# The order of loads and stores in one DMA queue: a vision tower with deformable sampling

## The diff under test

Loads are taken out of the body of the pair and put into a function of their own. While pair p is handled, each chunk's step first waits until TensorE has turned that chunk, loads the same buffer for pair p + 1, and then waits for the copies and stores the chunk. The first pair of image 0 is loaded ahead of the loop; the last pair of an image loads the first pair of the next.

```diff
-            def turn_pair(image, jj, free=True):
+            def load_chunk(image, jj, i):
+                src = x[image, :, :, :].rearrange("(h p) r w -> p h (r w)", h=CH)
+                sp.dma_start(xin[i][:], src[:, :, bass.ds((jj * 2 + i) * CPX, CPX)]).then_inc(x_loaded[i], 16)
+
+            def turn_pair(image, jj, then):
 
                 pair = image * NPAIR + jj
                 for i in range(2):
-                    if free:
-                        sp.wait_ge(rows_turned, pair * 4 + 2 * i - 2)
-                    src = x[image, :, :, :].rearrange("(h p) r w -> p h (r w)", h=CH)
-                    sp.dma_start(xin[i][:], src[:, :, bass.ds((jj * 2 + i) * CPX, CPX)]).then_inc(x_loaded[i], 16)
-                for i in range(2):
+                    if then is not None:
+                        sp.wait_ge(rows_turned, pair * 4 + 2 * i + 2)
+                        load_chunk(then[0], then[1], i)
                     sp.wait_ge(rows_act, pair * 2 + i + 1)
                     sp.wait_ge(rows_dve, pair * 2 + i + 1)
...
-            turn_pair(0, 0, free=False)
-            with nc.sync.Fori(1, NPAIR) as jj:
-                turn_pair(0, jj)
+            for i in range(2):
+                load_chunk(0, 0, i)
+            with nc.sync.Fori(0, NPAIR - 1) as jj:
+                turn_pair(0, jj, (0, jj + 1))
+            turn_pair(0, NPAIR - 1, (1, 0))
 
             def sample(b, turn):
                 if turn:
-                    with nc.sync.Fori(TPAIRS, NPAIR) as jj:
-                        turn_pair(b + 1, jj)
+                    with nc.sync.Fori(TPAIRS, NPAIR - 1) as jj:
+                        turn_pair(b + 1, jj, (b + 1, jj + 1))
+                    ends = isinstance(b, int) and b == B - 2
+                    turn_pair(b + 1, NPAIR - 1, None if ends else (b + 2, 0))
 
             def finish(b, attend, query, turn):
...
-                        turn_pair(b + 2, n)
+                        turn_pair(b + 2, n, (b + 2, n + 1))
```

## The computation

```python
queries = q_feat @ W_q.T                                  # 1024 queries of an image, at fixed points
off = (gelu(layer_norm(q_feat @ W_o1 + b_o1, ln_g, ln_b)) @ W_o2 + b_o2) * OFFSET_SCALE
sampling_points = ref[:, :, None, :] + off * scale        # 8 points for each query
sampled = bilinear_sample(feature_map, sampling_points)   # feature_map: [16, 256, 128, 128]
keys, values = sampled @ W_k.T, sampled @ W_v.T
h = softmax(queries . keys / sqrt(dh)) @ values           # over the 8 points
h = h + attention(layernorm(h)); h = h + ffn(layernorm(h))
```

## Baseline

| what | value |
|---|---|
| time, median of 3 runs | 9243.68 us |
| span of the profiled execution | 9274.9 us |
| TensorE matmul busy | 7317.8 us (79%) |
| VectorE busy | 4207.9 us (45%) |
| ScalarE busy | 2465.1 us (27%) |
| chain that ended last: TensorE / VectorE / DMA | 60% / 17% / 6% |
| the DMA part of that chain | `xin<-in_x`, 6% |
| load of a chunk, issue to landing, median | 6.3 us |
| store of a chunk, issue to landing, median | 4.4 us |

### One profiled run, no edit

The page is one execution under the profiler, slowest core; times in us unless marked ns, Lnnn a source line. Parts: engine busy times, 40 slices in busy tenths (PEclk is TensorE's granted clock), DMA queues, the critical chain, the costliest instruction groups (busy, mean ns, idle before and its releaser), DMA issues.

```text
span 9274.9 us, 114653 instructions
## 1 busy us (share of the span) xinstructions
PE 7317.8 (79%) x37248; PEld 6237.3 (67%) x37248; DVE 4207.9 (45%) x9982; ACT 2465.1 (27%) x6352; POOL 2544.8 (27%) x2436
## 2 busy tenths in 40 slices
PE   0488787878878788787878878788787888878888
PEld 0376675857768576675867758576685866758686
DVE  0244444453444444444453444444444454544444
ACT  0223222222222222222222222222222222222222
POOL 0041331413223142331413223132231422314140
PEclk9877778777777777778777787777777777687878
DMA  8554343433434344343433434344343443434130
GB/s 344 190 175 136 115 152 106 154 126 119 149 107 144 112 144 138 116 148 103 161 127 116 148 111 144 114 139 130 120 139 109 157 143 108 142 104 157 48 114 23
DMA packets 619952, 1236.35 MB, mean 133 GB/s; under 512 B 57233, under 2 KB 338257, under 8 KB 617425
## 3 DMA queue, kind: packets, MB, share of 16 engines
q0 software_dynamic: 184320, 604.13, 21.0%
q1 hardware_dynamic: 435152, 626.02, 19.5%
HBM read 877.61 MB, written 352.32 MB: 133 GB/s over the span
## 4 chain that ended last, share of the span: by engine, by line
PE 60%; DVE 17%; issue 7%; ACT 6%; DMA 6%; SPq 2%; another core or an unknown queue 1%; DVEq 1%; ACTq 0%; POOL 0%; POOLq 0%
PE bank L483 11%; PE bank L435 10%; PE bank L466 7%; DMA xin<-in_x 6%; DVE smp L946 6%; PE bank L690 5%; PE bank L697 5%; PE bank L556 5%; PE bank L420 4%; PE bank L447 3%; ACT probs L719 3%; ACT accT L719 2%; DVE smax L977 2%; PE bank L454 1%; PE bank L669 1%
## 5 line engine op out<-in xcount | busy, mean ns | idle before, releaser
L370 POOL DMA_INDIRECT xg<-pixel_rows,idx_now x2048 | 2275.1, 1111 | 3724.9 <-DVE smp L946 3156.1
L435 PE MATMUL bank<-queT,WKP 128*128 128x64 f32 (+1 forms) x8192 | 1406.8, 352 | 265.1 <-ACT accT L719 112.3
L946 DVE SCALAR_TENSOR_TENSOR smp<-xg,wgt,smp 128x256 f32<-128x256 f32 x3072 | 1240.4, 479 | 826.8 <-ACT smp L719 733.4
L435 PEld LDWEIGHTS bank<-queT,WKP 128*128 128x128 f32 x8192 | 1367.7, 265 | 311.1 <-issue 228.9
L420 PE MATMUL bank<-consts,xin 128*128 128x128 f32 x4096 | 711.3, 327 | 925.8 <-DMA xin<-in_x 529.8
L420 PEld LDWEIGHTS bank<-consts,xin 128*128 128x128 f32 x4096 | 572.8, 170 | 1039.3 <-issue 540.1
L483 PE MATMUL bank<-WV,accT 128*128 128x32 f32 x4096 | 997.3, 414 | 45.7 <-ACT accT L719 45.0
L483 PEld LDWEIGHTS bank<-WV,accT 128*128 128x128 f32 x4096 | 984.0, 334 | 66.5 <-ACT accT L719 65.9
L719 ACT ACTIVATE smpT<-bank 128x512 f32<-128x512 f32 x544 | 324.4, 598 | 2535.9 <-PE bank L447 2509.4
L466 PE MATMUL bank<-smpT,qkT 128*128 128x128 f32 x4096 | 874.9, 373 | 0.0
L965 DVE COPY qkT<-bank 128x512 f32<-128x512 f32 x512 | 534.3, 1089 | 684.9 <-PE bank L435 684.9
(11 more groups left out here) (141 smaller groups left out, 8046.1 us busy)
## 6 DMA issues: line engine op xcount, KB each, us to landing
xin<-in_x SPq DMA_DIRECT2D x512, 512.0 KB, 6.3
pixel_rows<-xrow SPq DMA_DIRECT2D x512, 512.0 KB, 4.4
pixel_rows<-xg SPq DMA_DIRECT2D x16, 4096.0 KB, 75.4
xg<-pixel_rows,idx_now POOLq DMA_INDIRECT x2048, 4.7
out<-hbuf SPq DMA_DIRECT2D x16, 1024.0 KB, 5.9
xg<-pixel_rows,qidx POOLq DMA_INDIRECT x256, 3.7
W<-in_w SPq DMA_DIRECT2D x2, 1024.0 KB, 8.4
WQKV<-in_wqkv SPq DMA_DIRECT2D x1, 768.0 KB, 5.4
```

The source lines that it names most:

```text
L370: nc.gpsimd.indirect_dma_start(out=xg[:, slot, r, :], out_offset=None, in_=pixel_pairs, in_offset=bass.IndirectOffsetOnAxis(ap=index, axis ...
L435: last = mm(work_bank[h][:, n * HQ:(n + 1) * HQ], WKP[:, n, h * P:(h + 1) * P], queT[:, n * DH // P, bass.ds(k * HQ, HQ)], start=True, sto ...
L946: ins = v.scalar_tensor_tensor(dst, xg[:, slot, k // 2, (k % 2) * C:(k % 2 + 1) * C], w(k), dst, ALU.mult, ALU.add)
```

## Measured

The edit saved 1.8% of the run time.

With the change the kernel takes 9077.37 us, the median of four runs (9061.28 to 9081.52), beside 9243.46 us before (9231.51 to 9247.53) on the same chip: a ratio of 0.9819, 95% interval 0.9805 to 0.9833, or 166 us less.

A forecast was written before the change was run, and what follows sets the result against it. It took TensorE's waits for loads, queued in SyncE's order behind both stores of the pair before, as the cost to cut. 9244 - 50 - 120 = 9074 us; it predicted 9075 us, 8 times in 10 between 8980 and 9190.

The forecast's parts named there:

- main cause: SyncE's load order: each load queued behind both stores of the pair before, though the first buffer came free a chunk earlier.
- that term: Image 0, turned with no other work beside it: loads some 4 us earlier, 3.5 us off each of 15 pairs, about 50 us.
- The second term: From 560 us on, pairs turned between attention steps: nearly all 197.8 us of load waits go, six tenths kept, about 120 us.
- The way to the other side: Each image's last stores behind two loads delay query gathers: 2 x 6.6 us for 15 images, about 9270 us; slower by over 0.2%: 0.06.

## Looking back

### Why the prediction held, and where its terms were off

The forecast was 9075 us; 9077 us came out. The main cause is the one it named: a load stood in SyncE's program behind the stores of both chunks of the pair before, each with its wait for the copies, although its buffer was free a chunk earlier, and TensorE waited for it. (A pair is two chunks of image rows of 512 KB, one for each buffer.) In image 0, which is turned into pixel rows with nothing beside it, the time of a pair is the time from the start of a chunk's transposes to the issue of the next load plus 4.7 us to the next transposes: 7.01 + 4.73 = 11.74 us before, 2.15 + 4.76 = 6.91 us after, and 3.97 + 4.73 = 8.70 us where each load was put behind the store of its own chunk (11.75, 7.0 and 8.6 in the mean of 15 pairs). With the new order in image 0 alone the kernel took 0.9937 of the time before (0.9914 to 0.9961), 58 us less; its trace has the first query gather 69 us earlier. The forecast had 50 us, 3.5 us a pair. By the trace that term was a little too small, because the load goes out 4.9 us earlier and not 4.

The second term, six tenths of the 198 us for which TensorE waited for loads after image 0, came out near its 120 us (166 - 58 = 108), but by another route than the forecast gave, so that its size fits is luck. It put the waits into the sampling stages (the attention steps over one image's samples), from one place there where TensorE went straight from the late load into its next matmuls. About three quarters of them, 150 us in 28 waits, are in the end stages (the work between one image's sampling and the next), two in each:

- With the load of the fourth pair of each end stage alone put ahead, the kernel took 0.9954 of the time before (0.9942 to 0.9966), 42 us less; with all seven pairs of the end stages, 0.9949. One wait of 4.9 us in each stage, in the mean, is on the path, and 2.8 us of it are kept. The other, 5.8 us at the second pair, was replaced by a wait for ScalarE's copy (7.3 us in one stage), and that stretch takes 15.8 us either way.
- The sampling stages had the rest, some 47 us in all. Without them 14 stages together became 15 to 17 us shorter, a third and not six tenths. Yet with the order changed in the sampling stages alone the kernel took 0.9959 (0.9946 to 0.9971), 38 us less, and its end stages, whose own loads kept the old order, were 50 us shorter in the trace.

What the forecast did not have is TensorE's clock in the end stages. The query projections, the matmuls that make the next image's queries, take 10.5 us at a granted clock of 1.00 (2.4 GHz) and 15.6 us where it averages 0.66, the first 10 us of it at 0.50 (1.2 GHz). In the five kernels that keep the old order in the sampling stages 32 of 70 such stretches are short; in the three with the new order there (it alone, the full change, and the full change with each load behind its own chunk's store) 40 of 42 are, all 14 with the full change. The Trainium skill, in "TensorE: Matmul & The Clock Gate", section "HAM oscillation — how this bites in real kernels", says that waits for transfers let the clock fall. The trace agrees only in part: the end stages of before have the same two waits of about 5 to 7 us whether their projections ran at 1.00 or at 0.66, and with the order changed in the sampling stages alone 12 of 14 ran at full clock behind unshortened waits.

The length of the sampling stage ahead does not tell the two kinds apart either. It is more even where the load waits are gone (309.7 to 310.6 us with the full change, 309.9 to 313.6 before), but in the five kernels with the old order there both kinds come after 310.9 us in the mean. What sorts them better is where the clock rises in the work: in all 42 stages of the three kernels with the new order it first rises 3.3 to 3.5 us behind the start of the last query-key matmul, in the 70 others 2.7 to 4.8 us behind it. Of those 70, 27 have the rise in the same quarter of a microsecond, and 22 of these are short; of the other 43 only 10 are. That the new order in the sampling stages comes with the full clock, and with a rise at the same place in every stage, is shown by the traces; why a rise at that place lets the next one come in time was not tried, and stays open.

The way to the other side that the forecast named, the last stores of an image landing late behind two loads and holding up the query gathers, is not seen. It would have been 13 us for each image. Stores land in 4.6 instead of 4.4 us in the median (5.2 instead of 3.1 in image 0), and GpSimd's idle time ahead of the query gathers, the first left out, is 924 us after and 910 before: under 1 us for each of 15 images.

The parts add up. Image 0 and the end stages together took 0.9888 of the time before, and their two parts alone give 0.9937 + 0.9949 - 1 = 0.9886. The sampling part is worth 0.9888 - 0.9819 = 0.7% on top of them, about 64 us, and 38 us alone; the intervals meet. By the traces nearly all of it lies in the end stages: without the sampling part they are 62 us longer in sum and the sampling stages 7, and 8 of 14 query projections are long instead of none.

Standing in front of the store matters as well. With each load one pair ahead but behind its own chunk's store the kernel took 0.9910 (0.9893 to 0.9927), so half of the gain was gone. By its trace that is 23 us in image 0, where the load leaves 1.8 us later for each pair, 14 us in the first end stage, and 48 us in the 14 others, where TensorE waits 3.5 us for the first load of the fourth pair, and 0.9 us with the full change (means of 14). There the load took 5.1 us from issue to its transposes behind a store and 4.0 in front of it. The Trainium skill, "DMA: Bandwidth & Descriptors", section "Queues, rings and completion order", says that a DMA engine takes a queue's descriptors in order. The trace agrees with it in the end stages, by these 5.1 and 4.0 us; image 0 does not show it, where the load took 4.65 us behind the store and 4.85 in front of it, so that the later issue alone was lost.

### What to carry to other kernels

For a queue that holds both loads and stores, write down for each load when its buffer came free and when the load went out; the difference, times the number of turns of a ring with nothing else in it, is what a new order can give. Then ask of each wait that it removes which engine ends the stretch next: of two waits of 5 to 6 us in each end stage one gave 2.8 us and the other none. Removing waits in one stage can also go with another clock in a later one, as here, so stages without any wait should be compared for their length too.

### What the runs showed of the hardware

The granted clock was not the same from one image to the next although the instructions were: the same 10.5 us of projections took 15.6 us in 8 of 14 stages before, two more lying between, and in none of these 14 with the full change. TensorE was busy all through the slow ones in the profile, 15.60 of 15.60 us at a mean clock of 0.66, and the clock stood at 0.50 for the first 10 us of them. With the old order of loads in the sampling stage ahead 32 of 70 such stretches ran at full clock, with the new one 40 of 42. A 512 KB load behind a store of the same size took 5.1 us to its use in the end stages and 4.0 in front of it, but 4.65 and 4.85 in image 0.
